# A two-layer binary residual block on eight cores: VectorE norms an image's lower half, then takes the larger sign of the image three back

## The chip, the cores and the metric

The kernel runs on all eight cores of one Trainium2 chip. Each core gets the whole input, 32 images of 256 channels and 28 x 28 pixels, and delivers 32 of the 256 output channels for all images. The metric is the device time of the slowest core, in microseconds (us). The engines of a core are named as in the profile: PE (TensorE, matrix products), DVE (VectorE), ACT (ScalarE), POOL (GpSimd) and SP (SyncE, which only issues DMAs here). Each runs its own instructions in order and meets the others at semaphores.

## What is computed

The reference does this twice, with weights of its own each time: it takes the sign of the input, convolves it with the signs of 3 x 3 weights, norms the result over the batch, adds the input, and applies a maxout of two slopes.

```python
def maxout(x, pos, neg):
    return p * relu(x) - n * relu(-x)
a1 = binary_activation(x, alpha_a1, beta_a1)
out = batchnorm(conv3x3(a1, binarize_weight(w1)), g1, b1)
out = maxout(out + x, pos1, neg1)
x1 = out
a2 = binary_activation(out, alpha_a2, beta_a2)
out = batchnorm(conv3x3(a2, binarize_weight(w2)), g2, b2)
out = maxout(out + x1, pos2, neg2)
```

## The kernel before

**First phase.** Every core convolves all 32 images for all 256 channels and keeps the products as 16-bit integers in `conv`. The 256 channels are two halves of 128 partitions: half 0, the lower, and half 1, the upper.

**Second phase**, in which the changed lines lie, is one loop, written once for each engine, over m = 0 to 43 (32 images, then 12 more rounds). For image m:

- PE writes the position-dependent term of the lower half into the bank `prod` 0 (`finish_spread(m, 0)`, two matmuls, L518). For the upper half it first copies the input through the identity into `prod` 1 (`finish_input`, four fp32 matmuls, L581), then adds the term (`finish_spread(m, 1)`, L518). In one image of four the input comes from DVE instead. Both banks are free only when DVE has read the image before: `finish_spread(m, 0)` waits for the lower norm of m-1, `finish_input(m)` for its upper norm.
- DVE norms each half, `normalize(m, o)`, L1099, from `conv` and the bank into `late`, an fp32 buffer of 4 slots.
- POOL adds the input to the lower half, `add_input(m)`, L1403, as soon as the lower norm is there.
- ACT takes two signs of each half, `signs2(m)`, four activations, L803 and L805: one goes into `q`, the other into `other_sign`, which lies in `w1t` and has two slots. It starts only when `larger_sign(m-2)` has read the slot, and needs the upper norm of m.
- DVE takes the larger of the two signs, `larger_sign(m)`, L1112, one fp16 operation with two inputs in SBUF. It comes three rounds later.
- SP loads inputs three images ahead and copies a core's own 32 channels out of `late`.

**Between these**, for a group of four images (a quad), the second convolution runs. With g = (m - 6) // 4 and step = (m - 6) % 4, PE does the channel sums of quad g in step 0 (`channel_sums`, L504; its second part needs `larger_sign(m-3)`), a box term in step 1, and the products of quad g (L610) in steps 1 to 3 and 0. DVE copies the channel sums in step 1 (L1133), the last quad's results in step 2 (L1127, twice), and in step 3 adds the input of the upper half into the bank (`add_upper`, L1107, in place of L581) and takes statistics (L1152, twice, from g = 1 on). POOL does a first box sum in step 2 (`hor`, L1325) and a second in step 3 (`box`, L1328).

**After the loop** ACT bends the core's own channels (L878 to L882), and PE (L691), ACT (L898, L900) and DVE (L1281) finish the second maxout. The order on each engine is the order of the code; no scheduler moves anything.

Of the kernel before, what the change touches and what calls it, by code (L numbers as in the profile page):

```python
# [16 lines left out]
IMAGES, CHANNELS, SIDE = 32, 256, 28  # L17
# [66 lines left out]
def binary_resnet_block(nc, x, w1, w2, params, ident16, rows16, const32, out):  # L84
# [5 lines left out]
    with ctx:  # L90
# [169 lines left out]
        def upper_by_vector(m):  # L260

            return (m - START) % QUAD == QUAD - 1
# [641 lines left out]
        def _(dve):  # L904
# [187 lines left out]
            def normalize(m, o):  # L1092
                slot = m % V_SLOTS
                dve.wait_ge(fin_term, 2 * m + o + 1)
                if m >= V_SLOTS and o == 0:
                    old = m - V_SLOTS
                    dve.wait_ge(signs_done, old + 1)
                    dve.wait_ge(own_moved[old % QUAD], 16 * (old // QUAD + 1))
                stt(late[:, slot, o, :].rearrange("p (r c) -> p r c", r=2),  # L1099
                    conv[:, m, o, :].rearrange("p (r c) -> p r c", r=2), scale[:, o:o + 1], prod[:, o, :, 0:TILE],  # L1100
                    ALU.mult, ALU.add).then_inc(fin_used, 1)

            def add_upper(m):

                dve.wait_ge(fin_term, 2 * m + 2)
                dve.wait_ge(half_loaded[1][m % X_SLOTS], 16 * (m // X_SLOTS + 1))
                tt(prod[:, 1, :, 0:TILE], xs[:, m % X_SLOTS, 1, :].rearrange("p (r c) -> p r c", r=2), prod[:, 1, :, 0:TILE],  # L1107
                   ALU.add).then_inc(upper_added, 1)

            def larger_sign(m):  # L1110
                dve.wait_ge(signs_done, m + 1)
                tt(inner(m), inner(m), other_sign[:, m % 2, :].rearrange("p (o r c) -> p o r c", o=HALVES, c=SIDE),  # L1112
                   ALU.max).then_inc(q2_ready, 1)

            def make_slopes():
                dve.wait_ge(q2_ready, IMAGES)
                ts(neg_diagonal, ident32, own_neg, None, ALU.mult)
                ts(bend_diagonal, ident32, own_bend, None, ALU.mult).then_inc(slopes_made, 1)

            def own_maxout(g):  # L1120
                dve.wait_ge(straight_ready, ON_VECTOR.index(g) + 1)
                stt(x1(g), x1(g), own_neg, spare(g, 0), ALU.mult, ALU.add).then_inc(x1_ready, 1)

            def copy_z2(g):
                dve.wait_ge(z2_done, g + 1)
                for r in range(2):
                    last = copy(z2(g)[:, TILE * r:TILE * r + TILE], z2_bank(g, r)[:, 0:TILE])  # L1127
                last.then_inc(z2_copied, 1)

            def copy_channel_sums2(g):  # L1130
                dve.wait_ge(chan_done, QUADS + g + 1)
                dve.wait_ge(box_ready, QUADS + g)
                copy(vert[:, 0:BAND], term[:, 0, 0:BAND]).then_inc(chan_copied, 1)  # L1133

            def last_box_sums():

                left = COL0 - 1
                dve.wait_ge(chan_copied, 2 * QUADS)
                link(tt(hor[:, :, :], band(vert, left), band(vert, left + 1), ALU.add))
                tt(box[:, QUADS - 1, :].rearrange(rc, c=SIDE), hor[:, :, :], band(vert, left + 2),  # L1140
                   ALU.add).then_inc(box_ready, 1)

            def statistics2(g):
                if g < QUADS - 1:
                    dve.wait_ge(z2_copied, g + 1)
                for r in range(2):
                    if g == QUADS - 1 and r:
                        own_maxout(ON_VECTOR[3])
                    if g == QUADS - 1:

                        dve.wait_ge(z2_done if r else first_done, g + 1 if r else 1)
                    last = nc.vector.bn_stats(zst[:, g, r, :], z2(g)[:, TILE * r:TILE * r + TILE] if g < QUADS - 1 else  # L1152
                                              z2_bank(g, r)[:, 0:TILE])
                last.then_inc(z2_stat, 1)
# [83 lines left out]
            rows(fboxval, ftapval)  # L1238
            for m in range(IMAGES + 3 * QUAD):
                g, step = (m - START) // QUAD, (m - START) % QUAD  # L1240
                if 0 <= m - 3 < IMAGES:
                    larger_sign(m - 3)
                if m < IMAGES:
                    normalize(m, 0)
                if step == 1 and 0 <= g < QUADS:
                    copy_channel_sums2(g)
                    if g == QUADS - 1:
                        last_box_sums()
                if step == 2 and 0 <= g - 1 < QUADS - 1:
                    copy_z2(g - 1)  # L1250
                if m < IMAGES and upper_by_vector(m):
                    add_upper(m)
                if step == 3 and 0 <= g - 1 < QUADS and m < IMAGES:
                    statistics2(g - 1)
                if m < IMAGES:
                    if upper_by_vector(m):
                        dve.wait_ge(upper_added, m // QUAD + 1)
                    normalize(m, 1)
                if m == IMAGES + 2:
                    make_slopes()  # L1260
                    own_maxout(ON_VECTOR[0])
                if m == IMAGES + 3:
                    own_maxout(ON_VECTOR[1])
                if m == IMAGES + 4:
                    own_maxout(ON_VECTOR[2])
                if step == 3 and 0 <= g - 1 < QUADS and m >= IMAGES:
                    statistics2(g - 1)
# [246 lines left out]
```

## Time and profile before

| | us |
|---|---|
| median of three timed runs | 430.93 (430.06 to 431.85) |
| the profiled execution | 431.33 |
| its span on the slowest core, core 6 | 429.5 |
| spans of the eight cores | 426.5 to 429.5 |
| DVE busy in the span | 391.4 (91%) |
| PE busy | 369.1 (86%) |
| ACT busy | 358.5 (83%) |
| POOL busy | 157.3 (37%) |

The second phase's loop starts at about 266 us of the span and ends at about 398 us on core 6. Busy time is an average over phases with different limits, so the rows below are from this loop: stretches of it, the chain of work that ended last (followed back from the last instruction), and the instructions of single engines in order of time. Unless a group names another, the core is core 6.

### The profile page before, as it was taken

The page shows a single profiled execution, that of the slowest core. Times are in us where ns is not written, and L with a number is a line of the kernel's source. Part 1 is how long each engine was busy: PE and PEld are TensorE (multiplying, and loading weights), DVE is VectorE, ACT ScalarE, POOL GpSimd, SP SyncE. Part 2 cuts the span into 40 slices and gives each one's busy share as a digit, 9 for nine tenths or more (in the row PEclk, how much of TensorE's full clock was granted, in tenths as well). Part 3 has the DMA queues.
Part 4 walks back from the last instruction along what each step waited for, and adds up shares of the span by engine and source line. Part 5 has one row for each costly group of instructions (what it writes and reads, how often), then busy time and mean ns, then how long its engine had stood idle before and what let it go on. Part 6 is the DMA issues. An engine that isn't in the chain of part 4 may idle for free.

```text
span 429.5 us, 8441 instructions; the slowest of 8 cores (426.5 to 429.5 us)
## 1 busy us (share of the span) xinstructions
PE 369.1 (86%) x3257; PEld 191.1 (44%) x3257; DVE 391.4 (91%) x609; ACT 358.5 (83%) x475; POOL 157.3 (37%) x184
## 2 busy tenths in 40 slices
PE   0089989899999999999999932669999999999994
PEld 0045545455555554555545510224444444445552
DVE  5669989999999999999999997798899999999986
ACT  1889988879899999898977732998989999999946
POOL 7004740540210402206026030545756666665041
PEclk9999989999999999999999985779999999999999
DMA  7979333233243342433052010768759668661016
GB/s 195 334 222 262 118 103 125 87 139 139 87 150 104 123 141 85 151 94 133 0 142 84 2 32 8 216 204 255 235 184 272 219 189 274 215 192 28 2 39 262
DMA packets 19294, 62.77 MB, mean 146 GB/s; under 512 B 3206, under 2 KB 4022, under 8 KB 19126
## 3 DMA queue, kind: packets, MB, share of 16 engines
q1 hardware_dynamic: 18678, 61.92, 45.9%
q8 instruction: 26, 0.43, 0.4%
q10 hardware_dynamic: 576, 0.30, 0.3%
q14 instruction: 14, 0.11, 0.1%
HBM read 55.79 MB, written 3.21 MB: 137 GB/s over the span
## 4 chain that ended last, share of the span: by engine, by line
DVE 41%; PE 28%; issue 16%; ACT 13%; DMA 1%; ACTq 0%; DVEq 0%
PE prod L566 12%; DVE late L1003 8%; DVE late L1099 7%; DVE late L1018 6%; PE prod L581 5%; DVE conv L1011 5%; DVE conv L1003 4%; DVE q L1112 4%; ACT q L725 2%; ACT conv L730 2%; PE prod L610 2%; PE prod L518 2%; PE prod L504 2%; ACT late L761 2%; PE term L504 1%
## 5 line engine op out<-in xcount | busy, mean ns | idle before, releaser
L566 PE MATMUL prod<-q,w1t 128*128 128x392 f16 (+3 forms) x1152 | 199.6, 331 | 0.6 <-ACT w1t L825 0.6
L566 PEld LDWEIGHTS prod<-q,w1t 128*128 128x128 f16 x1152 | 109.9, 98 | 83.5 <-issue 12.5
L1403 POOL TENSOR_TENSOR late<-late,xs 128x784 f32<-128x784 f32 x32 | 59.8, 1867 | 66.5 <-DVE late L1099 66.4
L1099 DVE SCALAR_TENSOR_TENSOR late<-conv,small,prod 128x784 f32<-128x784 int16 x64 | 65.1, 1023 | 8.8 <-PE prod L518 8.0
L803 ACT ACTIVATE q<-late,small 128x784 f16<-128x784 f32 x64 | 66.2, 1035 | 8.1 <-DVE q L1112 6.2
L766 ACT ACTIVATE late<-late 128x784 f32<-128x784 f32 x64 | 54.6, 853 | 18.3 <-DVE late L1018 17.5
L1018 DVE SCALAR_TENSOR_TENSOR late<-term,small,conv 128x784 f32<-128x784 f32 x60 | 61.6, 1027 | 6.4 <-PE term L518 6.4
L805 ACT ACTIVATE w1t<-late,small 128x784 f16<-128x784 f32 x64 | 65.8, 1028 | 0.0
L1011 DVE TENSOR_TENSOR conv<-conv,late 128x1568 int16<-128x1568 int16 x64 | 64.9, 1014 | 0.1
L1003 DVE SCALAR_TENSOR_TENSOR late<-late,prod 128x784 int16<-128x784 int16 x64 | 61.7, 963 | 2.9 <-ACT late L761 2.6
L761 ACT ACTIVATE late<-prod 128x784 int16<-128x784 f32 x64 | 52.4, 819 | 10.8 <-PE prod L566 10.7
L1318 POOL TENSOR_TENSOR vert<-sums 128x420 f16<-128x420 f16 x8 | 7.2, 906 | 144.6 <-ACT sums L785 144.6
L725 ACT ACTIVATE q<-xs,small 128x1568 f16<-128x1568 f32 x32 | 54.0, 1686 | 0.1
L581 PE MATMUL prod<-xs,c 128*128 128x392 f32 x96 | 42.0, 564 | 4.1 <-DVE late L1099 3.9
L1112 DVE TENSOR_TENSOR q<-q,w1t 128x1568 f16<-128x1568 f16 x32 | 41.8, 1306 | 0.5 <-ACT w1t L805 0.5
L610 PE MATMUL prod<-q,w2t 128*32 128x378 f16 (+3 forms) x792 | 37.7, 327 | 0.4 <-DVE conv L1127 0.4
L518 PE MATMUL prod<-box,place 64*128 64x392 f16 x132 | 23.3, 356 | 9.3 <-DVE late L1099 5.5
L1003 DVE SCALAR_TENSOR_TENSOR conv<-conv,prod 128x784 int16<-128x784 int16 x32 | 30.9, 964 | 0.5 <-ACT conv L761 0.5
L761 ACT ACTIVATE conv<-prod 128x784 int16<-128x784 f32 x32 | 26.0, 814 | 6.0 <-PE prod L566 5.6
L581 PEld LDWEIGHTS prod<-xs,c 128*128 128x128 f32 x96 | 17.8, 206 | 20.1 <-issue 7.3
L610 PEld LDWEIGHTS prod<-q,w2t 128*32 128x32 f16 x792 | 19.1, 96 | 13.5 <-issue 4.0
L518 PEld LDWEIGHTS prod<-box,place 64*128 64x128 bf16 x132 | 6.3, 94 | 36.2 <-issue 23.8
(232 smaller groups left out, 396.8 us busy)
## 6 DMA issues: line engine op xcount, KB each, us to landing
xs<-x SPq DMA_DIRECT2D x32, 784.0 KB, 4.4
xs<-x SPq DMA_DIRECT2D x64, 392.0 KB, 4.8
conv<-late SPq DMA_DIRECT2D x32, 98.0 KB, 4.7
out<-conv SPq DMA_DIRECT2D x8, 392.0 KB, 2.5
conv<-w SPq DMA_DIRECT2D x6, 384.0 KB, 8.8
conv<-w SPq DMA_DIRECT2D x1, 1152.0 KB, 18.8
c<-const ACTq DMA_DIRECT2D x1, 192.0 KB, 11.3
box<-rows SPq DMA_DIRECT2D x2, 85.8 KB
```

The lines of the kernel that those rows point to most:

```text
L566: last = nc.tensor.matmul(prod[:, i, r, 0:TILE].rearrange(rc, c=SIDE)[:, part[0], part[1]], w1c[:, GROUP_CHUNKS * i + c, :], window(n, h, ...
L581: nc.tensor.matmul(prod[:, 1, r, 0:TILE], ident32, xs[:, m % X_SLOTS, 1, TILE * r:TILE * r + TILE], start=True, stop=False)
L610: last = nc.tensor.matmul(z2_bank(g, r)[OWN * j:OWN * j + OWN, 0:TILE].rearrange(rc, c=SIDE)[:, part[0], part[1]], w2t[:, h, tap, :], wind ...
L725: nc.scalar.activation(inner(n), xs[:, k % X_SLOTS, :, :].rearrange("p o (r c) -> p o r c", c=SIDE), ACT.Sign, bias=sgn_b, scale=sgn_a[:, ...
L761: nc.scalar.activation(to.rearrange("p (r c) -> p r c", r=2), prod[:, i, :, 0:TILE], ACT.Copy, scale=1.0 / PACK).then_inc(upper_ready, 1)
L803: nc.scalar.activation(inner(m)[:, o, :, :], late[:, slot, o, :].rearrange(rc, c=SIDE), ACT.Sign, bias=bias_sign[:, o:o + 1], scale=scale_ ...
L805: last = nc.scalar.activation(other_sign[:, m % 2, o * PIX:(o + 1) * PIX], late[:, slot, o, :], ACT.Sign, bias=bias_sign[:, o:o + 1], scal ...
L1003: stt(to.rearrange("p (r c) -> p r c", r=2), up.rearrange("p (r c) -> p r c", r=2), -PACK, prod[:, i, :, 0:TILE], ALU.mult, ALU.add).then_ ...
L1011: tt(whole, whole, hl[:, n % 2, i - 1, :, :].rearrange("p o f -> p (o f)"), ALU.add).then_inc(ready, 1)
L1018: stt(z[:, o, :].rearrange("p (r c) -> p r c", r=2), stat_bank(n)[:, :, 0:TILE], boxval[:, o:o + 1], conv[:, n, o, :].rearrange("p (r c) - ...
L1099: stt(late[:, slot, o, :].rearrange("p (r c) -> p r c", r=2), conv[:, m, o, :].rearrange("p (r c) -> p r c", r=2), scale[:, o:o + 1], prod ...
L1403: tt(late[:, slot, 0, :], late[:, slot, 0, :], xs[:, m % X_SLOTS, 0, :], ALU.add).then_inc(x_added, 1)
```

## The change

In DVE's program of the second phase, two calls change places. The lower norm of image m now stands directly ahead of the larger sign of image m-3. Nothing is added or taken away, and no other engine's program changes.

```diff
             for m in range(IMAGES + 3 * QUAD):
                 g, step = (m - START) // QUAD, (m - START) % QUAD
+                if m < IMAGES:
+                    normalize(m, 0)
                 if 0 <= m - 3 < IMAGES:
                     larger_sign(m - 3)
-                if m < IMAGES:
-                    normalize(m, 0)
                 if step == 1 and 0 <= g < QUADS:
                     copy_channel_sums2(g)
```

The first place is DVE at the start of the loop, from the lower norm of image 2 to the upper norm of image 4. Before:

```order
L1099 SCALAR_TENSOR_TENSOR late<-conv,small,prod 128x784 [waits fin_term] x2
L1112 TENSOR_TENSOR q<-q,w1t 128x2x28x28 [waits signs_done]
L1099 SCALAR_TENSOR_TENSOR late<-conv,small,prod 128x784 [waits fin_term] x2
L1112 TENSOR_TENSOR q<-q,w1t 128x2x28x28 [waits signs_done]
L1099 SCALAR_TENSOR_TENSOR late<-conv,small,prod 128x784 [waits own_moved0,signs_done,fin_term]
L1099 SCALAR_TENSOR_TENSOR late<-conv,small,prod 128x784 [waits fin_term]
```

Changed:

```order
L1099 SCALAR_TENSOR_TENSOR late<-conv,small,prod 128x784 [waits fin_term] x3
L1112 TENSOR_TENSOR q<-q,w1t 128x2x28x28 [waits signs_done]
L1099 SCALAR_TENSOR_TENSOR late<-conv,small,prod 128x784 [waits fin_term]
L1099 SCALAR_TENSOR_TENSOR late<-conv,small,prod 128x784 [waits own_moved0,signs_done,fin_term]
L1112 TENSOR_TENSOR q<-q,w1t 128x2x28x28 [waits signs_done]
L1099 SCALAR_TENSOR_TENSOR late<-conv,small,prod 128x784 [waits fin_term]
```

The lower norms of images 3 and 4 each moved from behind the larger sign (of images 0 and 1) to ahead of it.

The second place is DVE in the middle of the loop, from the statistics of a step 3 to the upper norm of the next step 1. Before:

```order
L1152 BN_STATS zst<-conv 128x6 x2
L1099 SCALAR_TENSOR_TENSOR late<-conv,small,prod 128x784
L1112 TENSOR_TENSOR q<-q,w1t 128x2x28x28
L1099 SCALAR_TENSOR_TENSOR late<-conv,small,prod 128x784 x2
L1112 TENSOR_TENSOR q<-q,w1t 128x2x28x28
L1099 SCALAR_TENSOR_TENSOR late<-conv,small,prod 128x784
L1133 CAST vert<-term 128x420
L1099 SCALAR_TENSOR_TENSOR late<-conv,small,prod 128x784
```

Changed:

```order
L1152 BN_STATS zst<-conv 128x6 x2
L1099 SCALAR_TENSOR_TENSOR late<-conv,small,prod 128x784 x2
L1112 TENSOR_TENSOR q<-q,w1t 128x2x28x28
L1099 SCALAR_TENSOR_TENSOR late<-conv,small,prod 128x784 x2
L1112 TENSOR_TENSOR q<-q,w1t 128x2x28x28
L1133 CAST vert<-term 128x420
L1099 SCALAR_TENSOR_TENSOR late<-conv,small,prod 128x784 x2
```

The upper norm of one image and the lower norm of the next now stand together, and the larger sign follows the lower norm instead of preceding it.

## Rows read from the trace of the kernel before

**Rows 1.** Cores: span, mean granted TensorE clock.

```profile
core 2: 428.6 us, clock 0.954
core 6: 429.5 us, clock 0.963
```

**Rows 2.** Stretches: length, busy us (instructions) by engine, granted clock, DMA share, GB/s.

```profile
289.00:291.00 2.00, 2.00 (x6) 0.58 (x4) 0.06 (x1) 2.00 (x4) 1.80 (x1) 0.50 0.71 157
301.00:317.00 16.00, 16.00 (x236) 7.45 (x228) 14.62 (x17) 15.85 (x18) 11.20 (x7) 1.00 0.78 241
...
333.60:349.70 16.10, 15.98 (x232) 7.42 (x232) 16.01 (x19) 15.30 (x17) 9.86 (x6) 1.00 0.74 227
```

**Rows 3.** Chain that ended last, in the loop: start, length, what.

```profile
304.61 1.51 PE prod L581 x4
...
320.57 1.55 PE prod L581 x4
322.13 0.29 PE prod L518 x2
...
384.77 1.55 PE prod L581 x4
```

**Rows 4.** PE in time from 320 us: start, length, instruction, idle before.

```profile
322.33 1.25 PE L504 MATMUL term<-q,sel 128*32 128x420 f16 x24
...
324.13 0.34 PE L518 MATMUL prod<-box,place 64*128 64x392 f16 x2
...
331.51 0.34 PE L518 MATMUL prod<-box,place 64*128 64x392 f16 x2
```

**Rows 5.** The larger sign, L1112, over the whole span.

```profile
L1112 DVE TENSOR_TENSOR q<-q,w1t x32: 967/1149/1954, 275.8 to 397.2; 128x1568 f16<-128x1568 f16 x32
```

**Rows 6.** Groups of instructions from 320.5 to 384.7 us: busy, mean ns, idle before.

```profile
L1112 DVE TENSOR_TENSOR q<-q,w1t 128x1568 f16<-128x1568 f16 x17 | 22.3, 1313 | 0.0
```

**Rows 7.** DVE in time, step 1 and steps 3 and 0 of one quad.

```profile
339.38 1.84 DVE L1112 TENSOR_TENSOR q<-q,w1t 128x1568 f16<-128x1568 f16 x1
...
347.77 1.07 DVE L1112 TENSOR_TENSOR q<-q,w1t 128x1568 f16<-128x1568 f16 x1
348.77 1.02 DVE L1099 SCALAR_TENSOR_TENSOR late<-conv,small,prod 128x784 f32<-128x784 int16 x1
349.71 0.97 DVE L1107 TENSOR_TENSOR prod<-xs,prod 128x784 f32<-128x784 f32 x1
...
351.54 1.01 DVE L1099 SCALAR_TENSOR_TENSOR late<-conv,small,prod 128x784 f32<-128x784 int16 x1
```

**Rows 8.** POOL in time, in the same quad.

```profile
338.51 1.87 POOL L1403 TENSOR_TENSOR late<-late,xs 128x784 f32<-128x784 f32 x1 [1.94 <-DVE late L1099]
...
347.96 1.58 POOL L1325 TENSOR_TENSOR hor<-vert 128x392 f16<-128x392 f16 x1
```

**Rows 9.** POOL's first box sum, L1325, over the whole span: ns min/median/max.

```profile
L1325 POOL TENSOR_TENSOR hor<-vert x15: 839/847/1638, 39.2 to 392.4; 128x392 f16<-128x392 f16 x15
```

**Rows 10.** ACT in time at the end of the loop.

```profile
389.52 1.04 ACT L803 ACTIVATE q<-late,small 128x784 f16<-128x784 f32 x1
...
393.32 1.04 ACT L803 ACTIVATE q<-late,small 128x784 f16<-128x784 f32 x1
```

**Rows 11.** DVE in time at the start of the loop.

```profile
278.85 1.73 DVE L1112 TENSOR_TENSOR q<-q,w1t 128x1568 f16<-128x1568 f16 x1
```

**Rows 12.** PE in time at the start of the loop.

```profile
280.52 0.34 PE L518 MATMUL prod<-box,place 64*128 64x392 f16 x2
...
285.33 0.51 PE L518 MATMUL prod<-box,place 64*128 64x392 f16 x2 [2.48 <-DVE late L1099]
...
287.99 2.98 PE L581 MATMUL prod<-xs,c 128*128 128x392 f32 x4
...
292.87 1.58 PE L581 MATMUL prod<-xs,c 128*128 128x392 f32 x4
```

**Rows 13.** Core 2: PE, image 6's input.

```profile
287.93 2.54 PE L581 MATMUL prod<-xs,c 128*128 128x392 f32 x4
```

## The prediction

> **What bounds the kernel now.** I first read the spans of the cores: core 6 sets the time, core 2 is 0.9 us shorter [rows 1]. The change touches only the loop of the second phase, so I then read its stretches. From 301 to 317 us PE is busy all 16.00 us and DVE 14.62; in a later quad PE is busy 15.98 of 16.10 and DVE 16.01 [rows 2]. So first PE sets the pace and later DVE, with PE right behind. Third, the chain that ended last gives the period of a quad, by the start of its L581 of step 0: 320.57 - 304.61 = 15.96 us while PE leads, and (384.77 - 320.57) / 4 = 16.05 us while DVE leads [rows 3]. The reader should see how little there is between the two: with all of DVE's excess gone, a quad gains 0.1 us.
>
> Fourth, why DVE is that full. A larger sign takes 967 ns at its shortest, 1313 ns on average in the steady part [rows 5, 6]. In rows in order of time the cause is visible: POOL's L1403 runs from 338.51 to 340.38, the larger sign that starts at 339.38 ends at 341.22, 0.84 us after POOL [rows 7, 8]. It stood still until POOL was through. The reverse occurs too: POOL's L1325 takes 847 ns as a rule, but 1.58 us when it starts at 347.96 beside a larger sign that was there since 347.77 and ends at 348.84 [rows 7 to 9]. Whoever asks first holds the other up. In "SBUF — State Buffer", section "SBUF: two separate sides", the Trainium skill describes an exclusive lock between GpSimd and a VectorE operation with two SBUF inputs; these rows agree.
>
> **The change, part by part.** I call n0 and n1 the lower and upper norm, L the larger sign, and number by step; times in brackets below are relative to L581 of step 0.
>
> (a) *Contention.* Now L starts about 0.08 us before n0's end, and POOL's L1403 only 0.15 to 0.2 us after n0's end, since n0 releases it. So L asks first, takes 0.97 us and POOL waits. That saves DVE 4 x (1.313 - 0.967) = 1.4 us per quad [rows 5, 6]. What hides the gain is PE, with its floor of 15.96 us. POOL's additions come 0.9 us later; the work that covers this is ACT, which takes the upper half (1.9 us, two activations) before it needs the lower. If that cover were gone, 0.9 us per image would show. SP's loads and own-channel copies, queued behind `x_added`, move by the same 0.9 us; they serve images three and four ahead, that is 12 to 16 us later at 16 us a quad. I cost both at nothing.
>
> (b) *The new cycle.* L now stands between n0 and what follows it, and at two places that is on the path. In step 0 PE's second channel sum needs L. In step 3 `add_upper` must wait for n0 and L, though PE has the bank ready. I sum once around, from the start of n1 of step 3. n1 to n0 is 0.945 and n0 to L 0.945 (rows start 0.94 apart: 348.77, 349.71 [rows 7]); L 0.97 [rows 5] and 0.09 to PE (as from n1's end, 351.54 + 1.01 = 352.55 [rows 7], to the L581 that waits for it, 384.77 less two periods of 16.06, 352.65 [rows 3]); from L504 in step 0 to L518 of step 3 331.51 - 322.33 = 9.18 [rows 4]; L518 to n0 0.31 (0.29 and 0.02 of issue [rows 3]); n0 to L 0.945; L to `add_upper` 0.89 (0.97 less the 0.08 by which rows overlap); `add_upper` and the statistics, to n1, 351.54 - 349.71 = 1.83 [rows 7]. Sum 16.10 us, against 16.05 now and 15.96 in the first full quad. Over the five quads from 304.61 to 384.77: 5 x 16.10 - 80.16 = +0.35 us; in the first quad, PE's wait for L in step 0 adds 0.07. Term: **+0.4 us**. DVE's gain is not turned into time, since DVE now idles ahead of n0 of steps 1 and 3 until PE has the bank.
>
> (c) *The start of the loop.* Here L stands on DVE's path with its contention, 1.73 us for the second, the longest of all 1.95 [rows 5, 11]. Worked forward with the same durations on core 6: n0 of image 4 at 278.85 (where L was), L(1) at 279.79, n1(4) at 280.83 (L518 at 280.52 + 0.31 [rows 12]), n0(5) 281.78, L(2) 282.72, `add_upper` 283.61, n1(5) 284.61, and L581 of image 6 at 284.61 + 1.03 + 0.09 = 285.73, against 287.99 [rows 12]: 2.26 us earlier. But the granted clock there is 0.50 [rows 2], the lower level of 1.2 GHz; L581 takes 2.98 there and 1.58 at 292.87 [rows 12]. If it stays low just as long, up to 291.5, the run from L581(6) to L581(7) is twice L581 1.51, L518 0.27 and L504 1.1 less overlap [rows 3, 4], and one fast L518: 6.0 us. L581(7) comes at 291.75 instead of 292.87. Bounds: nothing (PE still slow for the whole 2.26 us more) and -2.9 us (the clock returns one step sooner); I take **-1.1 us on core 6**. On core 2 the same code gives nothing: there PE at the low clock leads from the start, n0(5) and L(2) merely change places ahead of the same `add_upper`, and L581 stays at 287.93 [rows 13]. Term: **0 on core 2**.
>
> (d) *The end of the loop.* ACT's `signs2` of the last image gates all that follows. It starts at 393.32, 8.55 us after the last L581 of step 0 (384.77); the one before starts at 389.52, 4.75 after it [rows 3, 10]. The latter needs L of step 1. That L now comes behind n0 of step 1, and this waits for PE: the second L504 of step 0 starts when L is through (1.83), L518 of step 1 1.80 later [rows 4] (3.63), n0 (3.94), L (4.88), its end (5.85), ACT (5.94). One `signs2` lasts 3.80 us (393.32 - 389.52), so the last starts at (9.74). Term: **+1.2 us**. ACT runs without a pause from there on, so nothing of it is hidden.
>
> **Sum.** Core 6: -1.1 + 0.4 + 1.2 = +0.5, so 430.0. Core 2: 0 + 0.4 + 1.2 = +1.6, so 428.6 + 1.6 = 430.2. Core 2 takes over as the slowest: 430.2 - 429.5 = +0.7 us. Against the profiled execution's own 431.33 (1.8 us more than its span) that is 432.0. That execution lies 0.4 above the median of 430.93, so the forecast for the median is **431.6 us**, 0.16% more than before.
>
> **Rivals.**
>
> *DVE's relief counts in full.* If PE could follow, each of seven quads gained the 1.4 us that contention costs, and the start 2 us more, less 1.2 at the end: about -10 us, 421. By the skill's lock rule alone (same page and section) one expects this. Against it stands PE at 15.98 of 16.10 us [rows 2]. Half-way forms exist if PE's busy time hides slack: 0.06.
>
> *The clock stays up at the start.* PE's pause of 2.48 us before 285.33 [rows 12] shrinks to pauses of under 1 us, since n0 releases PE before L. The low clock costs core 6 1.4 us in L581 (2.98 - 1.58) and about 1 in L504. If it stayed at 2.4 GHz there, core 6 would end 2 us sooner, near 428. The Trainium skill, in "TensorE: Matmul & The Clock Gate", section "What's actually happening", says that the throttle is the default and that activity lifts it, which speaks for this. But core 2 then gains about 1 us at most, and ends near 429.1: time about 430.4. Chance 0.16; still no measurable change.
>
> *L meets POOL's box sum in step 3 (the slower side).* POOL's chain in steps 2 and 3 is now: L ends (9.35), the blocked L1403 takes about 1.72 more, L1325 0.85, done at (11.95). L of step 3 asks at (12.3). With that margin of 0.35 us used up, L waits for L1325 and `add_upper` with it, 0.1 to 0.7 us per quad on the path of (b). For it: a blocked POOL operation may take its full 1.87 us and a fresh start after the release; against it: L1325 above ended only 0.70 us after the L it had waited for, less than its own 0.85. At 0.4 us in six quads: +2.4, so 433.9. Chance 0.14, and about 0.04 for other slower forms, in which POOL gets in ahead of L at its new place.
>
> **How the numbers follow.** Forecast 0.60 (430.6 to 432.5), rivals 0.06, 0.16 and 0.18. About 0.5%, or 2.15 us, is what a measurement of this kernel can tell from no change. Faster by more than that: 0.08. Slower by more: 0.17. Between: 0.75. The range reaches down past the clock rival, and up into the collision with POOL at its middle price: 429.2 to 433.5.
>
> **What would show it.** (a) L1112 at 0.97 to 1.0 us throughout, L1403 at about 2.7. (b) A quad period of 16.1; DVE idle ahead of L1099 by PE, DVE busy below 15 us per quad. (c) Core 6's L581 of image 6 about 2 us earlier, core 2's not. (d) The last `signs2` 9.7 us after the last L581 of step 0. The forecast is wrong if L1112 still shows over 1.2 us, if the period is off 16.1 by 0.2, or if the clock of the start differs on the slow cores.

## The result and the profile after

The changed kernel takes 431.75 us (median of 20 runs), the kernel before 430.39 (20 runs). The ratio is 1.0029, with a 95% interval of 1.0021 to 1.0038: it is slower by 0.9 to 1.6 us, which is real, but less than half of a per cent. The medians are over all runs; the ratio leaves out two of the changed kernel, 433.31 and 450.27 us, in which the chip was in a slower state. The forecast was 431.6 us against 430.93, so +0.7 us, with a range of 429.2 to 433.5; measured are +1.25 us (0.29% of 430.39).

The cores of the profiled execution (432.23 us), to be set beside [rows 1]:

```profile
core 0: 427.2 us, clock 0.961
core 1: 425.8 us, clock 0.967
core 2: 430.4 us, clock 0.952
core 3: 423.6 us, clock 0.973
core 4: 426.6 us, clock 0.969
core 5: 427.9 us, clock 0.956
core 6: 425.7 us, clock 0.965
core 7: 426.6 us, clock 0.964
```

In this execution core 2 is the slowest, as forecast (430.2 us; it has 430.4). That it is this core is luck: of the 18 executions that the ratio counts, core 2 is the slowest in four, and every core but 7 is in at least one. The spread has grown from 3 us to nearly 7: four cores are faster than in the profile before (by up to 4.9 us, core 3), four are slower. A kernel that waits for its slowest core shows nothing of the faster ones.

The groups of the steady part on core 2, 304 to 384.6 us, against [rows 6]:

```profile
L1403 POOL TENSOR_TENSOR late<-late,xs 128x784 f32<-128x784 f32 x20 | 49.0, 2452 | 23.2 <-DVE late L1099 23.2
L1099 DVE SCALAR_TENSOR_TENSOR late<-conv,small,prod 128x784 f32<-128x784 int16 x41 | 41.6, 1024 | 7.7 <-PE prod L518 6.0
...
L1112 DVE TENSOR_TENSOR q<-q,w1t 128x1568 f16<-128x1568 f16 x20 | 19.4, 968 | 0.0
```

The larger sign fell from 1313 to 968 ns, its time when nothing holds it up [rows 5]. GpSimd's addition bears it, 2452 ns where it took 1.87 us [rows 8]. And VectorE idles 7.7 us in five quads ahead of its norms, 6.0 of it until PE has the bank: the gain was turned into waiting. The stretch of one quad says the same (busy us of PE, its weight loads, VectorE, ScalarE and GpSimd, then granted clock, DMA share and GB/s), against the last of [rows 2]:

```profile
336.22:352.34 16.12, 15.91 (x224) 7.40 (x225) 14.68 (x19) 15.14 (x17) 11.45 (x6) 1.00 0.76 226
```

VectorE is busy 14.68 us instead of 16.01, PE 15.91 instead of 15.98, and the quad takes 16.12 us. The chain that ended last gives the period on core 2, against [rows 3]:

```profile
304.04 1.51 PE prod L581 x4
...
320.10 1.55 PE prod L581 x4
...
384.60 1.55 PE prod L581 x4
```

(384.60 - 320.10) / 4 = 16.125 us, where it was 16.05. VectorE in order of time, steps 1 and 3 of that quad, with GpSimd's addition of step 1 and PE's matmuls of step 3, against [rows 7]:

```profile
340.19 1.03 DVE L1099 SCALAR_TENSOR_TENSOR late<-conv,small,prod 128x784 f32<-128x784 int16 x1 [1.07 <-PE prod L518]
341.13 0.97 DVE L1112 TENSOR_TENSOR q<-q,w1t 128x1568 f16<-128x1568 f16 x1
341.36 2.46 POOL L1403 TENSOR_TENSOR late<-late,xs 128x784 f32<-128x784 f32 x1 [1.67 <-DVE late L1099]
...
348.52 0.97 DVE L1112 TENSOR_TENSOR q<-q,w1t 128x1568 f16<-128x1568 f16 x1
348.91 0.34 PE L518 MATMUL prod<-box,place 64*128 64x392 f16 x2
349.40 0.97 DVE L1107 TENSOR_TENSOR prod<-xs,prod 128x784 f32<-128x784 f32 x1
```

In step 1 VectorE waits 1.07 us for the bank; the larger sign, which used to fill that pause, stands behind the norm. In step 3 `add_upper` starts at 349.40, though PE's matmuls for it (L518) started at 348.91: with the 0.31 us that the prediction takes from such a start to VectorE they allow it at 349.22, and the larger sign holds it 0.2 us longer. The end of the loop on ACT, against [rows 10]:

```profile
390.57 1.04 ACT L803 ACTIVATE q<-late,small 128x784 f16<-128x784 f32 x1 [0.32 <-issue]
392.45 1.03 ACT L803 ACTIVATE q<-late,small 128x784 f16<-128x784 f32 x1
394.32 1.04 ACT L803 ACTIVATE q<-late,small 128x784 f16<-128x784 f32 x1
```

The last `signs2` starts at 394.32, 9.72 us after the last L581 of step 0 at 384.60; before it was 8.55.

At the start of the loop the cores part. Core 6, PE, against [rows 12]:

```profile
282.41 1.25 PE L504 MATMUL term<-q,sel 128*32 128x420 f16 x24 [0.54 <-DVE q L1112]
284.41 1.55 PE L581 MATMUL prod<-xs,c 128*128 128x392 f32 x4 [0.75 <-DVE late L1099]
...
287.64 1.58 PE L581 MATMUL prod<-xs,c 128*128 128x392 f32 x4
```

Here the pauses are short and L581 of image 6 takes 1.55 us, not 2.98. On core 2, against [rows 13]:

```profile
279.68 2.95 PE L581 MATMUL prod<-xs,c 128*128 128x392 f32 x4 [0.85 <-DVE late L1099]
...
288.02 2.63 PE L581 MATMUL prod<-xs,c 128*128 128x392 f32 x4 [0.41 <-DVE late L1099]
```

PE is at the lower clock already for image 4 (2.95 us), and image 6 comes at 288.02, where it came at 287.93.

### One table for all that follows

Three distances, from the one profiled execution of each kernel; of the last two, the period is the same on every core within 0.03 us and the end within 0.07. **Start**: from the last row of L475 ahead of the loop to L581 of image 10, which takes the time at which a core enters the loop out of the comparison. **Period**: of a quad, from image 10 to image 30. **End**: from L581 of image 30 to the last `signs2`. From there all kernels need 36.0 to 36.3 us to their last instruction. All are worked out from the rows in order of time of the eight cores.

| kernel | start, fastest to slowest core | period | end |
|---|---|---|---|
| before | 38.13 to 39.78 | 16.05 | 8.55 |
| changed | 35.51 to 39.77 | 16.13 | 9.72 |

On a core whose clock is low from image 2 to image 6, as core 2's in both profiles, the loop's start gives nothing (39.75 on core 2 before, 39.71 after), the period costs 5 x 0.08 = 0.4 us, the end 1.17. That is 1.5 us, against 1.25 measured.

### The profile page after: what moved, and what is told of

It is laid out like the page before. It is cut to its first block, busy times and chain, and to the rows that moved or that the text cites. A ratio compares the mean times of both kernels' runs of the same rounds, so it can differ in the third digit from the quotient of the medians.

```text
span 430.4 us, 8441 instructions; the slowest of 8 cores (423.6 to 430.4 us)
## 1 busy us (share of the span) xinstructions
PE 371.3 (86%) x3257; PEld 191.4 (44%) x3257; DVE 379.1 (88%) x609; ACT 357.7 (83%) x475; POOL 169.2 (39%) x184
## 4 chain that ended last, share of the span: by engine, by line
PE 38%; DVE 33%; issue 13%; ACT 11%; DMA 3%; SPq 1%; ACTq 0%; DVEq 0%
PE prod L566 12%; PE prod L581 10%; DVE late L1003 8%; DVE late L1018 6%; DVE conv L1011 5%; PE prod L610 4%; DVE conv L1003 4%; PE prod L518 3%; DVE late L1099 3%; DMA conv<-w 3%; ACT q L725 2%; PE term L504 2%; PE prod L504 2%; DVE q L1112 2%; PE term L610 2%
## 5 line engine op out<-in xcount | busy, mean ns | idle before, releaser
L1403 POOL TENSOR_TENSOR late<-late,xs 128x784 f32<-128x784 f32 x32 | 76.7, 2396 | 55.6 <-DVE late L1099 55.6
L581 PE MATMUL prod<-xs,c 128*128 128x392 f32 x96 | 44.4, 592 | 4.7 <-DVE late L1099 4.7
L1112 DVE TENSOR_TENSOR q<-q,w1t 128x1568 f16<-128x1568 f16 x32 | 31.4, 980 | 2.1 <-ACT w1t L805 2.1
L518 PE MATMUL prod<-box,place 64*128 64x392 f16 x132 | 23.7, 369 | 7.0 <-DVE late L1003 3.9
L581 PEld LDWEIGHTS prod<-xs,c 128*128 128x128 f32 x96 | 18.7, 217 | 22.3 <-DVE late L1099 9.1
L504 PE MATMUL term<-q,sel 128*32 128x420 f16 x384 | 20.3, 346 | 1.5 <-DVE q L1112 1.5
```

Source lines behind the costliest of these rows:

```text
L581: nc.tensor.matmul(prod[:, 1, r, 0:TILE], ident32, xs[:, m % X_SLOTS, 1, TILE * r:TILE * r + TILE], start=True, stop=False)
L1403: tt(late[:, slot, 0, :], late[:, slot, 0, :], xs[:, m % X_SLOTS, 0, :], ALU.add).then_inc(x_added, 1)
```

## The experiments

My theory was the sum of the prediction: a gain at the start that reaches only cores whose TensorE clock is up, 0.4 us lost in the steady part because the larger sign lies on PE's path, 1.2 us lost at the end through ACT. The rivals: the loss sits at the start; VectorE's relief should count and GpSimd's delay eats it; the cores differ for another reason than the clock. e1, e2, e3 and e6 ran on one chip beside the same runs of the kernel before, e4, e5, e7 and e8 on a second, e9 to e11 on a third, and e12 on a fourth. e4, e5 and e6 have one run each, which carries a trace but no comparison of times.

### Where the parts of the loss sit: e1, e2, e3

e1, the new order at the start only:

```diff
-                if m < IMAGES:
+                norm_first = m < START
+                if norm_first and m < IMAGES:
                     normalize(m, 0)
                 if 0 <= m - 3 < IMAGES:
                     larger_sign(m - 3)
+                if not norm_first and m < IMAGES:
+                    normalize(m, 0)
```

> The new order only at the start of the loop (m below 6), the old one from m = 6 on. Theory (terms of the prediction): the start's gain stays (L581 of image 6 about 2.0 us earlier after the first matmul of the loop on cores whose TensorE clock is up there, about 0.1 where it is low), the period of a quad is that of before, 16.05 us, and the last signs2 starts 8.55 us after the last L581 of step 0. The time is 0.5 to 1.3 us below the kernel before, 1.5 to 2.5 below the changed one. Rival, that the cost sits at the start (ACT's signs begin 0.95 us later there, and never catch up): slower than before, by about 1 us.

e2 is the same with `norm_first = m >= START`:

> The old order for m below 6, the new one from m = 6 on. Theory: no gain at the start, a period of 16.12 us in place of 16.05, and 9.7 us in place of 8.55 from the last L581 of step 0 to the last signs2; together 1.6 us over the kernel before (432.0), a little over the changed kernel too. Rival, that the start carries the loss: the time of before.

e3 with `norm_first = m < IMAGES - 2`:

> The changed kernel with the old order again for images 30 and 31 (m of 30 and more). Theory: the period stays 16.12 us, the last signs2 starts 8.6 to 8.8 us after the last L581 of step 0 instead of 9.7, and the time is 1.0 us below the changed kernel, so within 0.3 us of the kernel before. Rival, that the end's 1.2 us are a consequence of where ACT stands after 26 images and not of the two larger signs of images 27 and 28: no change against the changed kernel.

| kernel | ratio to before, 95% | start | period | end |
|---|---|---|---|---|
| e1, new at the start only | 1.0006 (0.9988 to 1.0024) | 35.79 to 39.70 | 16.05 | 8.55 |
| e2, new from image 6 on | 1.0038 (1.0025 to 1.0051) | 37.94 to 39.78 | 16.13 | 9.73 |
| e3, old for images 30 and 31 | 1.0014 (0.9991 to 1.0037) | 35.42 to 38.04 | 16.13 | 8.52 |

The distances came as expected, and they add: each follows the stretch of the loop in which the order was changed, and no other. e2 costs 1.6 us, as expected: the end's term and the period's, with nothing won at the start on any core. So the loss of the changed kernel comes from the order in images 6 to 31, and not from the start.

e1 missed its time. I had expected 0.5 to 1.3 us less than before, and by the ratio it is 0.3 us more, with an interval that holds zero. Its cores show a reason:

```profile
core 5: 424.7 us, clock 0.971
core 6: 428.1 us, clock 0.954
core 7: 428.6 us, clock 0.954
```

Core 5 has the start's gain (35.79 us) and is 3.9 us ahead of core 7, which has not (39.70). One core of eight at the lower clock is enough, and the metric sees that one alone. There is more to it: in the three of e1's twelve executions that took 431.73, 432.83 and 433.50 us, one or two cores show a mean clock of 0.948, and in the 24 of the kernel before on that chip no core is below 0.953. So at the start the new order can also leave a core slower than it was; e5 below has a trace of such a core.

e3 confirmed the end's term in the trace (8.52 us, from L581 at 381.85 to the last `signs2` at 390.37), but its time could not be told from either kernel; e12 below tells them apart.

### VectorE and GpSimd, and which holds up which: e4, e5, e6

e4 and e5 cut GpSimd's addition of the input to 8 of 784 pixels, in the old and in the new order, and leave out the rest of it:

```diff
-                tt(late[:, slot, 0, :], late[:, slot, 0, :], xs[:, m % X_SLOTS, 0, :], ALU.add).then_inc(x_added, 1)
+                tt(late[:, slot, 0, 0:8], late[:, slot, 0, 0:8], xs[:, m % X_SLOTS, 0, 0:8], ALU.add).then_inc(x_added, 1)
```

> The kernel before, with POOL's addition of the input cut to 8 of 784 pixels of each lower half (the rest of that addition is left out), so that POOL hardly holds VectorE up. Theory: L1112 falls from 1.31 to 0.97 us, that is 1.4 us per quad, but PE sets the floor, and the period of a quad is 15.95 to 16.0 us against 16.05; the time falls by 0.5 us in the steady part and up to 2.5 at the start. Rival, that VectorE's time is what counts: the period falls by the full 1.4 us, to 14.6 or 14.7, and the time by 8 us or more.

> The changed kernel with the same small addition on POOL (8 of 784 pixels; the rest of that addition left out). In the changed kernel L1112 is at 0.97 already, so by the theory the period stays at 16.12 to 16.13 us: the order alone, without any contention, costs 0.15 us per quad against the small addition in the old order. Rival, that POOL's additions, which now come later (they wait for the larger sign), hold the loop through ACT or SP: the period falls to 16.0.

The steady part of e4 on core 0, its slowest: groups from 304 to 384 us, then one stretch:

```profile
L1112 DVE TENSOR_TENSOR q<-q,w1t 128x1568 f16<-128x1568 f16 x20 | 19.4, 970 | 0.0
...
L1403 POOL TENSOR_TENSOR late<-late,xs 128x8 f32<-128x8 f32 x20 | 4.0, 200 | 67.7 <-DVE late L1099 67.7
```

```profile
320.00:336.00 16.00, 15.88 (x225) 7.41 (x224) 14.80 (x19) 15.04 (x16) 2.43 (x6) 1.00 0.75 228
```

With GpSimd's addition almost gone, in the old order, the larger sign takes 970 ns and VectorE is busy 14.80 of 16.00 us, as in the changed kernel. The period on all cores is 16.01 us. VectorE was given 4 x (1.313 - 0.970) = 1.4 us per quad and the loop gained 0.04. So contention does not set the pace; PE, busy 15.88 of 16.00 us, is what is left as the floor. The one run took 429.93 us.

e5 has a period of 16.13 us and an end of 9.72, as the changed kernel has with the full addition. So GpSimd's later additions cost nothing, as costed, and the order alone costs 0.12 us per quad (16.13 against 16.01). Its one run took 433.62 us. Four of its cores have starts of 39.6 us and more, and core 3, its slowest, has L581 of images 3, 4 and 6 all at 2.95 us:

```profile
287.84 2.95 PE L581 MATMUL prod<-xs,c 128*128 128x392 f32 x4 [0.56 <-DVE late L1099]
...
293.74 1.58 PE L581 MATMUL prod<-xs,c 128*128 128x392 f32 x4
```

From L581 of image 6 to that of image 7 it takes 5.90 us, where core 2 of the changed kernel takes 4.29 (2.63 us of it L581): the clock came back one image later. The start of this core is 41.32 us, 1.5 us above the longest of the kernel before. That GpSimd's small addition brings this about is not excluded, but e1 shows such low clocks with the full one.

e6 keeps the new order at the start and in steps 1 and 2 only, with the old one in steps 0 and 3 and for images 30 and 31:

```diff
-                if m < IMAGES:
+                norm_first = m < START or (m < IMAGES - 2 and step in (1, 2))
+                if norm_first and m < IMAGES:
                     normalize(m, 0)
```

> The new order at the start and, in the steady part, only in steps 1 and 2; the old order in steps 0 and 3. By the count of instructions this should be the best of both (the two places at which the larger sign lies on PE's path have the old order back): a period of 15.96 to 16.05 us. By the collision with POOL it should be worse than either: the addition of step 2 now starts only after the larger sign of step 2, then the box sum L1325 follows, and the larger sign of step 3 asks while L1325 runs; it shows 1.7 to 1.9 us in step 3 and the period is 16.3 to 16.5 us, the time 2 us over the kernel before.

VectorE, then GpSimd, in steps 2 and 3 of a quad of e6 on core 0 (GpSimd's lines are numbered 3 higher):

```profile
347.59 1.56 DVE L1112 TENSOR_TENSOR q<-q,w1t 128x1568 f16<-128x1568 f16 x1
349.07 1.02 DVE L1099 SCALAR_TENSOR_TENSOR late<-conv,small,prod 128x784 f32<-128x784 int16 x1
350.01 0.97 DVE L1107 TENSOR_TENSOR prod<-xs,prod 128x784 f32<-128x784 f32 x1
```

```profile
345.07 2.45 POOL L1406 TENSOR_TENSOR late<-late,xs 128x784 f32<-128x784 f32 x1 [1.01 <-DVE late L1099]
347.48 0.84 POOL L1328 TENSOR_TENSOR hor<-vert 128x392 f16<-128x392 f16 x1
```

The addition of step 2 was held up by the larger sign of step 2, so the box sum came at 347.48, and the larger sign of step 3, which asked at 347.59, waited for its end at 348.32 and finished 0.83 us later. It took 1.56 us (expected 1.7 to 1.9), and `add_upper` started so much later. The period is 16.48 us, within the 16.3 to 16.5 expected, and the one time 432.29 us, 1.4 above the median of the kernel before (2 expected). Choosing the better order step by step gives the worst period of all, because where GpSimd's work of step 2 lies decides what the larger sign meets in step 3.

### The clock at the start of the loop: e7 to e12

e7 and e8 put 26 matmuls into PE's pause of 9.7 us ahead of the loop; their results go to a bank that is overwritten before anybody reads it. e7 is the kernel before, e8 is e1:

```diff
             pe.wait_ge(stat_used, 2 * IMAGES)
+            for k in range(KEEP_AWAKE):
+                nc.tensor.matmul(prod[:, 0, 0, 0:TILE], ident, q[:, (IMAGES - 1) % Q_SLOTS, 0:TILE], start=True, stop=True)
             turn_rows(2)
```

> The kernel before with 26 extra matmuls of 392 columns on PE in its pause of 9.7 us ahead of the loop, whose results nobody reads. If what the slowest core loses is the low clock at the loop's start, L581 of images 3 and 4 takes 1.55 us on all eight cores (2.95 on some so far), L581 of image 10 starts 38.1 us after the last L475 or sooner on all of them instead of 39.7, and the time falls by 1 to 2.5 us. Rival, that the slow cores are slow for another reason, such as the time at which they enter the loop: no change, 430.9.

> The same 26 matmuls with the new order at the loop's start only (m below 6). The start's gain, which so far only the cores at the high clock get, should then reach all eight: L581 of image 10 starts 35.8 us after the last L475, or 37 to 38 us where the clock falls at image 6, against 39.7 on the slowest core of both kernels. The time is 2.5 to 4.5 us below the kernel before, about 427.5. Rival, that the extra matmuls delay the loop or the clock falls again at image 6 on some core in every run: 428.5 to 430.

e7: 0.9992 (0.9982 to 1.0002). e8: 1.0004 (0.9989 to 1.0018). No change in either, and both expectations failed. The stretches of e8's core 2 (the last number but two is the granted clock):

```profile
263.00:268.00 5.00, 2.42 (x18) 0.89 (x18) 4.12 (x13) 2.65 (x4) 2.33 (x2) 0.92 0.27 82
268.00:275.00 7.00, 4.72 (x10) 2.02 (x11) 4.37 (x6) 6.11 (x7) 3.23 (x3) 0.50 0.70 201
```

The clock did come up (0.92 from 263 to 268 us), and it fell again (0.50 from 268 to 275), with PE busy 2.42 of 5.00 us in the first stretch and waiting for norms between its matmuls. By this alone the clock theory was neither shown nor refuted, so the next three also fill these pauses. e9 is e1 with this, e10 the kernel before (with 10 in place of 2 ahead of image 6), e11 the changed kernel:

```diff
+KEEP_AWAKE = 24
+AWAKE = {(1, 0): 4, (1, 1): 2, (2, 0): 2, (2, 1): 7, (3, 1): 4, (4, 1): 4, (5, 1): 3, (6, 0): 2}
...
+            def keep_awake(count):
+
+                for k in range(count):
+                    nc.tensor.matmul(prod[:, 2, 1, 0:TILE], ident, q[:, Q_SLOTS - 1, 0:TILE], start=True, stop=True)
...
             pe.wait_ge(stat_used, 2 * IMAGES)
+            keep_awake(KEEP_AWAKE)
             turn_rows(2)
...
+                keep_awake(AWAKE.get((m, 0), 0))
                 if m < IMAGES:
                     finish_spread(m, 0)
...
+                keep_awake(AWAKE.get((m, 1), 0))
                 if m < IMAGES:
                     finish_spread(m, 1)
```

> The new order at the loop's start only, with extra matmuls whose results nobody reads, on PE: 24 in its pause ahead of the loop and 2 to 7 in each of its pauses of images 1 to 6 (28 in all). The 26 ahead of the loop alone did not hold the clock: it fell again after image 1. If the clock is what sets the slowest core, now L581 of images 2, 3, 4 and 6 takes 1.55 us on all eight cores, L581 of image 10 starts 34.5 to 36 us after the last L475 of the loop's start, and the time is 427 to 428.5, 0.5 to 0.9% under the kernel before. Rival, that the cores differ for another reason or the matmuls cost as much as they save: within 0.5 us of the kernel before.

> The kernel before with the same extra matmuls (10 in place of 2 ahead of image 6, where PE's pause is 2.5 us). By the clock theory all eight cores show 1.55 us for these L581, L581 of image 10 starts 36 to 37 us after the last L475, and the time is 428 to 429.5. Rival: no change against the kernel before.

> The changed kernel with the extra matmuls of e9. With the clock held, the start's gain should reach the slowest core too, and the change be worth the sum of its three terms on every core: against e10 about -1.3 at the start, +0.4 in the steady part, +1.17 at the end, so within 0.5 us of e10, and 1.5 us above e9 (period 16.13 instead of 16.05 us, 9.7 instead of 8.55 at the end).

Last, e12 is e3 with these matmuls:

> The changed kernel with the extra matmuls of e11 and the old order for images 30 and 31, as in e3. e3 showed the end's term in its trace (8.52 us in place of 9.72), but its times were too scattered to show it in them. With the clock held the scatter is a third of that. Theory: 1.2 us below e11, so a ratio to the kernel before of 0.9905 - 0.0028 = 0.988, and within 0.5 us of e9 (0.9872). Rival, that something after the loop takes the 1.2 us up: the ratio of e11, 0.9905.

| kernel | us | ratio to before, 95% | start, fastest to slowest | period | end |
|---|---|---|---|---|---|
| e10, before, held | 426.45 | 0.9912 (0.9898 to 0.9926) | 35.27 to 35.30 | 16.06 | 8.55 |
| e11, changed, held | 426.31 | 0.9905 (0.9892 to 0.9918) | 33.47 to 33.67 | 16.13 | 9.72 |
| e9, new at the start, held | 424.48 | 0.9872 (0.9854 to 0.9890) | 33.76 to 34.84 | 16.05 | 8.55 |
| e12, old for images 30 and 31, held | 424.90 | 0.9864 (0.9844 to 0.9885) | 33.48 to 33.56 | 16.13 | 8.53 |

The spans of e10 and e9, fastest and slowest core of each:

```profile
core 0: 422.1 us, clock 0.991
...
core 2: 424.1 us, clock 0.981
```

```profile
core 0: 420.5 us, clock 0.984
...
core 4: 423.9 us, clock 0.977
```

Matmuls that compute nothing make the kernel 4 us faster. In e10 the starts of the eight cores lie within 0.03 us, where they lay 1.65 us apart, and every L581 of images 2, 3, 4 and 6 takes 1.55 us. e9 is 6.0 us, or 1.1 to 1.5%, below the kernel before, and 2.0 below e10: with the clock held, the new order at the start pays in the time too. Its core 4 still lost the clock at image 6 (L581 there took 2.32 us), and in the profiled execution that core is the slowest. The direction is that of the clock theory, but I had its size too small: 428 to 429.5 us expected for e10 and 427 to 428.5 for e9. Both start sooner than expected (35.3 us in e10, not 36 to 37; 33.8 to 34.8 in e9, not 34.5 to 36), which accounts for a part of that; the rest stays open.

PE on core 6 of e10 around image 6 (the kernel's lines stand 3 higher in number, so L584 is L581), where ten such matmuls (line 636) fill the pause that was 2.48 us [rows 12] and end 0.7 us before VectorE frees the bank, so that they delay nothing:

```profile
279.38 1.83 PE L636 MATMUL prod<-q,c 128*128 128x392 f16 x10
281.94 0.34 PE L521 MATMUL prod<-box,place 64*128 64x392 f16 x2 [0.72 <-DVE late L1110]
282.21 1.25 PE L507 MATMUL term<-q,sel 128*32 128x420 f16 x24
283.94 1.55 PE L584 MATMUL prod<-xs,c 128*128 128x392 f32 x4 [0.48 <-DVE late L1110]
```

e11 against e10 is the change with the clock taken out: 35.28 - 33.48 = 1.8 us won at the start, 5 x 0.07 = 0.35 lost by the period, 1.17 lost at the end; a net gain of 0.3 us in the traces. The medians differ by 0.14 us, which the intervals can't tell from nothing. In e12 the old order for two images takes the end's 1.2 us back: its end is 8.53 us, and its median 1.4 us below e11's (on another chip; against the kernel before on each chip, the intervals of the two ratios do not overlap). By their intervals e12 and e9 can't be told apart; they are the fastest versions that ran.

## Why the prediction was right, and where it was not

**What bounds the kernel.** Right: PE's floor. With contention gone e4 has a period of 16.01 us, where I had put 15.96 for PE alone and 16.05 for the old order.

**(a) Contention.** Right. The larger sign asks first, takes 0.97 us, and DVE's 1.4 us per quad went into idle time. L1403 takes 2.45 us, 0.25 less than I wrote. That POOL's delay costs nothing is shown by e5.

**(b) The new cycle.** Right in kind, a little small: 16.10 us forecast, 16.13 measured. The term was +0.4 us. From image 6 to image 30 core 2 took 96.12 us before (287.93 to 384.05) and 96.58 after (288.02 to 384.60), +0.46. Of the two places that I named, the trace shows the one in step 3 (0.2 us); how the loss divides between them was not separated.

**(c) The start.** Here a step failed. I took the low clock on core 6 to last as long as before and put its gain at 1.1 us. In the profiled execution that core's clock stayed up, as it did on cores 1, 3 and 4 too, and its start fell from 39.19 to 35.53 us, a gain of 3.7. In the profile before, all five cores whose clock was up for images 3 and 4 had lost it by image 6 (L581 of 2.23 to 2.98 us); in the profile after, four of six kept it (1.55 us). My rival had this case, with a chance of 0.16, but gave core 6 only 2 us by it, and let core 2 gain too, 1 us at most. By the prediction's own list of signs, a start clock that differs on the slow core speaks against it, and core 6 was the slowest. What the runs showed in its place: what the new order gives here hangs on each core's clock. It is 1.8 us where the clock is up in both kernels (e10, e11), 3.7 on core 6, nothing on a core that stays low, and core 3 of e5 lost 1.5 us against the longest start before. The miss left the forecast alone since the other half of the term held: on core 2, 0 forecast, 0.04 to 0.13 us measured, and such a core sets the time. It was luck that core 2, from which I had taken this, was again one of them.

**(d) The end.** Right: 9.74 us forecast, 9.72 measured; e3 and e12 undo it with two images in the old order.

**The sum.** Core 2: 430.2 forecast, 430.4 measured, of which 0.2 us is that it entered the loop later (last L475 at 264.26 in place of 264.04). Of the time: +0.7 forecast, +1.25 measured by the ratio. The forecast mixed the old slowest core 6 with the new one, core 2. On a core that was at the low clock in both kernels the terms make +1.6, nearer to what 20 runs give.

**The rivals.** DVE's relief in full did not come, neither in the changed kernel nor in e4. The collision with POOL's box sum did not come in the changed kernel either: the box sum of step 2 ends at 348.08 us and the larger sign asks at 348.52, a margin of 0.44 us where I had 0.35:

```profile
344.84 2.44 POOL L1403 TENSOR_TENSOR late<-late,xs 128x784 f32<-128x784 f32 x1 [1.01 <-DVE late L1099]
347.24 0.84 POOL L1325 TENSOR_TENSOR hor<-vert 128x392 f16<-128x392 f16 x1
```

It is a real mechanism all the same: in e6, which moves the larger sign of step 3 up by one norm, it costs 0.35 us per quad.

## What to carry to other kernels

Freeing a busy engine is worth what the next engine behind it leaves: ask for the period with the cost gone altogether before arguing about the cost. A swap in a software pipeline has separate prices for its start, its steady part and its end, and here the swap pays only at the start. Made only there it won nothing by itself (e1, ratio 1.0006), and 2.0 us once TensorE's clock was held up (e9 against e10). Where the slowest of eight cores is the metric, look at why the cores differ before anything else: a gain that seven cores get and one does not is worth nothing, and which core that is changes from one execution to the next.

## What I had not expected of the hardware

The granted clock after a long pause of TensorE is not only a matter of that pause. After 26 matmuls in the 9.7 us pause the clock was up at 263 us and down again from 268 on. With the pauses between the next matmuls filled as well, L581 of images 2, 3, 4 and 6 took 1.55 us on all eight cores of e10, at a granted clock of 1.00, the upper level of 2.4 GHz, and the kernel became 4 us shorter. "TensorE: Matmul & The Clock Gate", section "What's actually happening", in the Trainium skill describes the lower clock as the default that activity lifts; that agrees with these traces.

A GpSimd addition that waits for VectorE's larger sign did not take its own 1.87 us after the release. It showed 2.45 us in all, starting 0.2 us after a larger sign of 0.97 us, so it ended about 1.7 us after it (341.36 and 341.13 in the rows above). And the collision worked both ways, in the rows read always in favour of the one that had asked first: VectorE 1.56 us in place of 0.97 (e6), GpSimd 2.45 in place of 1.87.
